# Moving the query projection, its sum of squares and its scaling forward in each step of a one-core attention and expert kernel

## The chip, the core and the metric

The kernel runs on one core of one Trainium2 chip. The metric is the device time of one execution in microseconds (us). The engines are PE (TensorE, with PEld for its weight loads), DVE (VectorE), ACT (ScalarE), POOL (GpSimd) and SP (SyncE); each works through its own list of instructions in the order in which the kernel writes them, and semaphores tie the lists together.

## What is computed

The reference is one gated block of a Flamingo-like model: a self and cross attention, then a mixture of experts. Cut to what matters here:

```python
ln_out = _ln(hidden_states, ln_w, ln_b)
q  = _ln(_fp8_linear_pertensor(ln_out, wq,  ...).reshape(b, s, g, hpg, d), qln_w, qln_b)
qx = _ln(_fp8_linear_pertensor(ln_out, wqx, ...).reshape(b, s, g, hpg, d), qxln_w, qxln_b)
k, v   = ...            # from ln_out, k normalised like q
kx, vx = ...            # from the context, kx normalised
core = _gqa(q, k, v)    # softmax(q k^T / sqrt(d)) v
xout = _gqa(qx, kx, vx)
catq = _div_clamp_fp8(concatenate([core, xout]), proj_smooth)
x = x + tanh(g_xattn) * einsum(catq, wproj) * scale
x = x + tanh(g_ffn) * moe(layernorm(x))      # 64 experts, 6 per token, and a shared expert
```

There are 4 batches of 256 tokens, 8 groups of 2 query heads of 128, a self and a cross part.

## The kernel before

The attention runs in 32 *subs* (`NSUB`), one for each pair of a group and a batch. A loop over `i` from 0 to 33 is written out once in each engine's program, and holds three subs at a time: `s0 = sub(i)` is being projected, `s1 = sub(i - 1)` is in its softmax, `s2 = sub(i - 2)` is being finished. A step is one pass of that loop. Each sub has four rows of work, r = 0 to 3: self heads 0 and 1, cross heads 0 and 1.

What one row passes through: `scores(s, r)` (PE, line 1531, six matmuls into one of two halves of `s_ps`), `maxes` (DVE, L1117), `exps` (ACT, L798), `recip` (DVE, L1122), `p_norm` (POOL, L543), `fill_pT` (PE, L1540, transposes the weights), `evac_pT` (DVE, L1128). `fill_pv` (PE, L1550) multiplies a pair of rows with the values, `y_of` (ACT, L812) takes that out, `magic` and `round_cat` quantise it (DVE L1134 to L1140, POOL L550 and L553), `fill_op` (PE, L1564) applies the output weights, `add_acc` (DVE, L1151) adds up.

What the queries of the next sub pass through in the same step: `project_q` (PE, L1487, 16 matmuls into both banks of `proj_ps`), `squares_q` (ACT, L740, into `sq`), `sums` (DVE, L1083, `sq` to `ss`), `rstd_q` (POOL, L524 and L528), `scaled_q` (DVE, L1103, `proj_ps` to `q_tok`), `fill_Tq` (PE, L1501), `evac_Tq`, `q_hi` (ACT, L761, L783), `qk_lo` (DVE, L1113), and then the scores of the next step. `project_q` writes over the keys' projection, so it waits for `scaled_kv` (DVE, L1092, `k_tok`). Keys are turned by `fill_Tk` (PE, L1513) in the steps with even i alone.

The order of work is written by hand: each engine's loop body lists its calls. PE's step is: `project_kv`, `fill_pT(s2, 3)`, `fill_Tq(s1, 1)`, weights, `scores` 0 and 1, `fill_pv(s2, 1)`, weights, `scores` 2 and `project_q`, `fill_pT` 0 and 1, weights, `fill_Tk` (even i), `fill_op`, `scores` 3, `fill_pv(s1, 0)`, `fill_Tq(s0, 0)`, `fill_pT` 2, `fill_Tk` (even i). "Weights" are turned and split pieces of the weights of the next groups (`weight_fills`, L1408, L1410, L1578 on PE; L1028, L1031, L1042, L1071 on DVE); of every 8 steps those with i mod 8 of 0, 2, 3, 6 and 7 have them, the last group none in 6 and 7; those of 0, 6 and 7 are the large ones (`WQ`, `KV`) and stand ahead of `project_q` among other places. The aux bank that a fill uses comes free when the fill two places before it has been taken out (`pe_free`).

Of the kernel before, what the change touches and what calls it, by code (L numbers as in the profile page):

```python
# [5 lines left out]
def flamingo_kernel(nc: bass.Bass, t: dict, out: bass.AP):  # L6
# [38 lines left out]
    with ctx:  # L45
# [256 lines left out]
        def sub(a):  # L302
            return Sub(a) if 0 <= a < NSUB else None

        def kv_at(i):

            n, t = (i + 1) // 2, 1 - i % 2
            return (n, t) if n < NU else None

        def kv_seq(n, t):  # L310

            return 0 if (n, t) == (0, 0) else 4 * n + 2 * t - 1

        def q_seq(a):
            return min(2 * a + 2, 2 * NSUB - 1)

        def weight_fills(i, slot):


            j, at = i // 8, i % 8  # L320
            nxt = j + 1 < G // 2
            if at == 6 and nxt:
                return [("KV", c, x, j + 1) for c, x in {1: KV_ORDER[0:1], 2: KV_ORDER[1:3], 3: KV_ORDER[3:4]}[slot]]
            if at == 7 and nxt:
                return {2: [("WQ", 0, 2 * j + 2)], 3: [("WQ", 1, 2 * j + 2)]}.get(slot, [])
            if j < G // 2 and at in (0, 2, 3) and slot < 3:
                return [{0: ("WQ", slot - 1, 2 * j + 1), 2: ("WP", slot - 1, 2 * j), 3: ("WP", slot - 1, 2 * j + 1)}[at]]
            return []
# [611 lines left out]
        def _(dve):  # L940
# [135 lines left out]
            def weights_lo(i, slot):  # L1076
                for kind, a, *at in weight_fills(i, slot):
                    {"KV": kv_lo, "WQ": wq_lo, "WP": wp_lo}[kind](a, *at)
# [19 lines left out]
            def scaled_q(s):  # L1098

                dve.wait_ge(rstd_ready, q_seq(s.a) + 1)  # L1100
                if s.a > 0:
                    dve.wait_ge(aux_filled, Fill("TX", s.a - 1).filled)
                nc.vector.tensor_tensor(  # L1103
                    q_tok[:, :, :].rearrange("p x (a d) -> p x a d", d=D),
                    proj_ps[:, :, :].rearrange("p x (a d) -> p x a d", d=D),
                    rstd[:, 4:12].rearrange("p (x a) -> p x a", x=2).unsqueeze(3).to_broadcast([P, 2, 4, D]),
                    ALU.mult).then_inc(qk_normed, 1)
# [35 lines left out]
            def add_acc(s):  # L1143

                f = Fill("O", s.a)
                dve.wait_ge(aux_filled, f.filled)
                dst = acc[:, TPB * s.b:TPB * (s.b + 1), :].rearrange("p a b -> p (a b)")
                if s.g == 0:
                    ins = nc.vector.tensor_copy(dst, aux_ps[:, f.bank, :])
                else:  # L1150
                    ins = nc.vector.tensor_tensor(dst, aux_ps[:, f.bank, :], dst, ALU.add)  # L1151
                ins.then_inc(aux_free[f.bank], 1)
# [72 lines left out]
            for i in range(NSUB + MAXLAG):  # L1225
                s0, s1, s2, kv = sub(i), sub(i - 1), sub(i - 2), kv_at(i)
                if kv:
                    sums(kv_seq(*kv), 4)
                if i == 0:
                    quant_less(2)  # L1230
                if s1:
                    maxes(s1, 0)
                weights_lo(i, 1)
                if s1:
                    maxes(s1, 1)
                    qk_lo(s1.a, "TX")
                    recip(s1, 0)
                if kv:
                    scaled_kv(*kv)
                if s1:  # L1240
                    recip(s1, 1)
                if s2:
                    magic(s2, 1)
                if i == NSUB + 1:
                    logits_less_max(0, *early)
                weights_lo(i, 2)
                if s1:
                    maxes(s1, 2)
                    evac_pT(s1, 0)
                if i == 0:  # L1250
                    quant_exponents(3)
                    quant_round(3)
                    quant_less(3)
                if s0:
                    sums(q_seq(s0.a), 8)
                if s1:
                    evac_pT(s1, 1)
                weights_lo(i, 3)
                if i >= 3:
                    add_acc(sub(i - 3))  # L1260
                if s1:
                    maxes(s1, 3)
                    recip(s1, 2)
                if s0:
                    scaled_q(s0)
                if s1:
                    recip(s1, 3)
                if i in (NSUB - 1, NSUB):
                    x1_norm(i - NSUB + 1)
                if s0 and s0.gi == 0:  # L1270
                    qk_lo(s0.n, "TKs")
                if s1:
                    evac_pT(s1, 2)
                    magic(s1, 0)
                if s0:
                    qk_lo(s0.a, "TQ")
                if s0 and s0.gi == 0:
                    qk_lo(s0.n, "TKx")
                if s1:
                    evac_pT(s1, 3)  # L1280
                if i == NSUB - 4:

                    dve.wait_ge(gate_ready, 1)
                    link(nc.vector.tensor_scalar(gate[:, 1:2], gate[:, 0:1], scal[:, 4:5], scal[:, 5:6],
                                                 ALU.mult, ALU.mult))
                if i in (NSUB - 4, NSUB - 2, NSUB):
                    wait_sum((i - NSUB + 4) // 2)
                    x1_stats((i - NSUB + 4) // 2)
# [93 lines left out]
        def _(pe):  # L1382
# [93 lines left out]
            def project_q(s):  # L1476

                seq = q_seq(s.a)
                if s.b == 0:
                    wait_drained(("WQ", 0, s.g), ("WQ", 1, s.g))  # L1480
                wait(pe, qk_normed, seq)
                wait(pe, v_ready, min(s.a + 2, 2 * NU))
                for t in range(TPB):
                    for x in range(2):
                        for c in range(HC):
                            for part in range(2):
                                ins = nc.tensor.matmul(proj_ps[:, t, x * 256:(x + 1) * 256],  # L1487
                                                       xq[:, s.b, 3 * x, c, t * P:(t + 1) * P],
                                                       wqT[:, s.gi, part, c, x * 256:(x + 1) * 256],
                                                       start=(c == 0 and part == 0), stop=(c == HC - 1 and part == 1))  # L1490
                ins.then_inc(proj_done, 1)
# [90 lines left out]
            def fill_weights(i, slot):  # L1582
                for kind, a, *at in weight_fills(i, slot):
                    {"KV": fill_kv, "WQ": fill_wq, "WP": fill_wp}[kind](a, *at)
# [32 lines left out]
            for i in range(NSUB + MAXLAG):  # L1617
                s0, s1, s2, kv = sub(i), sub(i - 1), sub(i - 2), kv_at(i)
                if kv:
                    project_kv(*kv)  # L1620
                if s2:
                    fill_pT(s2, 3)
                if s1:
                    fill_Tq(s1, 1)
                fill_weights(i, 1)
                if s1:
                    scores(s1, 0)
                    scores(s1, 1)
                if i == NSUB + 1:
                    fill_fT(2)  # L1630
                if s2:
                    fill_pv(s2, 1)
                if i == NSUB + 1:
                    router_logits(0)
                    router_logits(1)
                fill_weights(i, 2)
                if s1:
                    scores(s1, 2)
                if s0:
                    project_q(s0)  # L1640
                if s1:
                    fill_pT(s1, 0)
                    fill_pT(s1, 1)
                fill_weights(i, 3)
                if s0 and s0.gi == 0:
                    fill_Tk(s0.n, 0)
                if i >= 3:
                    fill_op(sub(i - 3))
                if s1:
                    scores(s1, 3)  # L1650
                if s1:
                    fill_pv(s1, 0)
                if s0:
                    fill_Tq(s0, 0)
                if s1:
                    fill_pT(s1, 2)
                if s0 and s0.gi == 0:
                    fill_Tk(s0.n, 1)
                if i == NSUB:
                    fill_fT(0)  # L1660
                    fill_fT(1)
# [167 lines left out]
```

## Time and profile before

| | |
|---|---|
| median of 3 runs | 798.06 us (796.53 to 799.0) |
| the profiled execution | 796.67 us, of which the span is 794.9 us |
| PE matmul busy | 717.0 us, 90% of the span |
| PE weight load busy | 584.5 us, 74% |
| DVE, ACT, POOL busy | 604.7 us (76%), 466.3 us (59%), 448.1 us (56%) |
| mean granted TensorE clock | 0.989 of full speed |

The span is the time from the first to the last instruction; 1.8 us of the execution lie around it. The attention loop fills the span from about 43 us to 610 us; after it come the router and the experts. Engine times say how long an engine was at work, not whether anybody waited for it: for that the waits and the order of time of one step have to be read. A matmul row's length includes the time that its result takes to come through, so two neighbouring rows of PE overlap.

### The profile page before, as it was taken

How to read it: one execution, taken by the hardware profiler on the slowest of the kernel's cores; microseconds unless marked ns; L12 is line 12 of the kernel's file. 1: busy time of each engine (PE TensorE's matmuls, PEld its weight loads, DVE VectorE, ACT ScalarE, POOL GpSimd, SP SyncE). 2: the span in 40 equal slices, each digit the busy share in tenths (PEclk: the TensorE clock that was granted, in tenths of full speed). 3: DMA queues.
4: the chain of work that ended last, by engine and by line, in shares of the span. 5: the costliest groups of instructions: out<-in, count | busy, mean ns of one | idle time of the engine just before them, and what ended most of it. 6: DMA issues, size and time to landing. Idle time of an engine off the chain costs nothing.

```text
span 794.9 us, 15421 instructions
## 1 busy us (share of the span) xinstructions
PE 717.0 (90%) x4913; PEld 584.5 (74%) x4913; DVE 604.7 (76%) x1286; ACT 466.3 (59%) x1179; POOL 448.1 (56%) x585
## 2 busy tenths in 40 slices
PE   3748899899999989999998999998978799999996
PEld 3646787778888778888886878877856666777775
DVE  6867888788898869788887888888888783454444
ACT  5646867677686766768677676866655232222221
POOL 2425777566767756677776667776866315222220
PEclk9979999999999999999999999999999999999999
DMA  6310100100001010001001010000002015666661
GB/s 186 113 54 1 33 23 1 54 28 28 1 27 29 1 54 28 27 1 28 28 2 52 3 34 2 27 1 2 1 1 61 21 48 148 192 194 190 189 186 54
DMA packets 44479, 42.76 MB, mean 54 GB/s; under 512 B 3717, under 2 KB 43386, under 8 KB 44410
## 3 DMA queue, kind: packets, MB, share of 16 engines
q1 hardware_dynamic: 41706, 36.61, 15.1%
q0 software_dynamic: 1536, 5.28, 2.5%
q8 instruction: 36, 0.59, 0.3%
q14 instruction: 33, 0.27, 0.1%
q10 hardware_dynamic: 1168, 0.01, 0.1%
HBM read 39.52 MB, written 2.37 MB: 53 GB/s over the span
## 4 chain that ended last, share of the span: by engine, by line
PE 63%; DVE 18%; ACT 7%; issue 6%; POOL 4%; ACTq 1%; DMA 0%; POOLq 0%; DVEq 0%
PE out_ps L1760 8%; PE s_ps L1531 7%; PE proj_ps L1487 6%; PE pT_ps L1540 6%; PE proj_ps L1472 6%; PE aux_ps L1550 5%; PE aux_ps L1564 5%; DVE q_tok L1103 5%; PE aux_ps L1501 4%; PE proj_ps L1463 4%; POOL rstd L528 3%; PE work_ps L1752 3%; DVE ss L1083 2%; PE work_ps L1774 2%; PE aux_ps L1408 2%
## 5 line engine op out<-in xcount | busy, mean ns | idle before, releaser
L543 POOL TENSOR_SCALAR p_sb<-p_sb,psum_row 128x256 f32<-128x256 f32 x256 | 125.5, 507 | 67.6 <-DVE psum_row L1122 66.3
L798 ACT ACTIVATE p_sb<-s_ps,negmax 128x256 f32<-128x256 f32 x256 | 118.5, 473 | 64.0 <-DVE negmax L1117 62.8
L1550 PE MATMUL aux_ps<-pT_sb,v_sb 128*128 128x512 f32 x256 | 120.7, 593 | 4.0 <-DVE pT_sb L1128 4.0
L1531 PE MATMUL s_ps<-kT,qT 128*128 128x256 f32 x768 | 112.3, 289 | 8.2 <-DVE qT L1113 4.6
L1128 DVE COPY pT_sb<-pT_ps 128x512 f32<-128x512 f32 x128 | 87.6, 685 | 41.2 <-PE pT_ps L1540 40.5
L550 POOL TENSOR_TENSOR y_bf<-y_bf,mg_bf 128x512 bf16<-128x512 bf16 x64 | 85.9, 1342 | 58.4 <-DVE mg_bf L1140 58.3
L1531 PEld LDWEIGHTS s_ps<-kT,qT 128*128 128x128 f32 x768 | 97.6, 190 | 18.3 <-issue 18.3
L1117 DVE TENSOR_REDUCE negmax<-s_ps 128x2 f32<-128x512 f32 x128 | 86.4, 683 | 5.9 <-PE s_ps L1531 5.6
L528 POOL TENSOR_TENSOR rstd<-var,minus_half 128x8 f32<-128x8 f32 (+1 forms) x64 | 85.7, 1339 | 5.3
L553 POOL TENSOR_TENSOR catq<-y_bf,mg_bf 128x512 fp32r<-128x512 bf16 x64 | 79.6, 1243 | 5.0
L1564 PE MATMUL aux_ps<-wpT,catq 128*128 128x256 f32 x512 | 69.1, 288 | 5.9 <-DVE wkvT L1031 4.8
L1760 PE MATMUL out_ps<-eo,onehot 128*128 128x256 f32 x512 | 72.7, 293 | 0.6 <-ACT eo L910 0.6
L1540 PE MATMUL pT_ps<-ident,p_sb 128*128 128x128 f32 x512 | 71.9, 273 | 0.9 <-POOL p_sb L543 0.7
L1760 PEld LDWEIGHTS out_ps<-eo,onehot 128*128 128x128 f32 x512 | 64.8, 189 | 9.6 <-issue 8.3
L1487 PE MATMUL proj_ps<-wqT,xq 128*128 128x256 f32 x512 | 67.2, 284 | 4.0 <-DVE k_tok L1092 4.0
L1550 PEld LDWEIGHTS aux_ps<-pT_sb,v_sb 128*128 128x128 f32 x256 | 44.0, 190 | 35.4 <-issue 35.4
L1564 PEld LDWEIGHTS aux_ps<-wpT,catq 128*128 128x128 f32 x512 | 63.2, 190 | 6.8 <-DVE wkvT L1031 5.5
L1487 PEld LDWEIGHTS proj_ps<-wqT,xq 128*128 128x128 f32 x512 | 63.8, 191 | 4.3 <-issue 4.3
L1540 PEld LDWEIGHTS pT_ps<-ident,p_sb 128*128 128x128 f32 x512 | 59.4, 140 | 6.6 <-POOL p_sb L543 2.5
L761 ACT ACTIVATE qk_f<-aux_ps,vec 128x512 f32<-128x512 f32 x64 | 49.9, 780 | 23.4 <-PE aux_ps L1501 20.9
L634 POOL DMA_INDIRECT gx<-rows_dram,idx_cur x28 | 28.5, 1019 | 62.0 <-DVE w_slot L1332 54.3
L1501 PEld LDWEIGHTS aux_ps<-ident,q_tok 128*128 128x128 f32 x256 | 28.7, 142 | 46.4 <-DVE q_tok L1103 46.3
(188 smaller groups left out, 1394.9 us busy)
## 6 DMA issues: line engine op xcount, KB each, us to landing
w_up_a<-in_L_ffn_gate_up_proj SPq DMA_DIRECT2D x16, 384.0 KB, 3.5
w_up_b<-in_L_ffn_gate_up_proj SPq DMA_DIRECT2D x16, 384.0 KB, 3.6
wp_raw<-in_L_xattn_wproj SPq DMA_DIRECT2D x16, 256.0 KB, 2.9
w_down_a<-in_L_ffn_down_proj SPq DMA_DIRECT2D x16, 192.0 KB, 3.7
w_down_b<-in_L_ffn_down_proj SPq DMA_DIRECT2D x16, 192.0 KB, 3.6
w_raw<-in_L_xattn_w_kv_x SPq DMA_DIRECT2D x8, 256.0 KB, 4.6
w_raw<-in_L_xattn_wq SPq DMA_DIRECT2D x7, 256.0 KB, 2.7
w_raw<-in_L_xattn_wqx SPq DMA_DIRECT2D x7, 256.0 KB, 3.0
```

The costliest lines, as they stand in the source:

```text
L528: nc.gpsimd.tensor_tensor(rstd[:, at], var8[:, at], minus_half[:, 0:w], ALU.pow).then_inc(rstd_ready, 1)
L543: ins = nc.gpsimd.tensor_scalar(p_sb[:, r, st, :], p_sb[:, r, st, :], rsum[:, r, st:st + 1], 1.0, ALU.mult, ALU.mult)
L550: nc.gpsimd.tensor_tensor(yc_bf[:, ty, :], yc_bf[:, ty, :], mg_bf[:, ty, :], ALU.add).then_inc(catq_ready, 1)
L798: ins = nc.scalar.activation(p_sb[:, r, st, :], s_ps[:, r % 2, st, :], ACT.Exp, bias=negmax[:, r, st:st + 1], accum_out=psum_row[:, r, st: ...
L1117: nc.vector.tensor_reduce(negmax[:, r, :], s_ps[:, r % 2, :, :], AX.X, ALU.max, negate=True).then_inc(max_ready, 1)
L1128: nc.vector.tensor_copy(pT_sb[:, r // 2, r % 2, :, :], pT_ps[:, r % 2, :, :]).then_inc(pT_ready, 1)
L1487: ins = nc.tensor.matmul(proj_ps[:, t, x * 256:(x + 1) * 256], xq[:, s.b, 3 * x, c, t * P:(t + 1) * P], wqT[:, s.gi, part, c, x * 256:(x + ...
L1531: ins = nc.tensor.matmul(s_ps[:, k % 2, st, :], qT[:, a, ty, h, st * P:(st + 1) * P], kT[:, b, ty, s.gi, :], start=(i == 0), stop=(i == 2))
L1540: ins = nc.tensor.transpose(pT_ps[:, r % 2, tt, st * P:(st + 1) * P], p_sb[:, r, st, tt * P:(tt + 1) * P], ident[:, :])
L1550: ins = nc.tensor.matmul(aux_ps[:, f.bank, :], v_sb[:, (2 * s.n + tt) % VRING, ty, s.gi, :], pT_sb[:, ty, :, tt, :], start=(tt == 0), stop ...
L1564: ins = nc.tensor.matmul(aux_ps[:, f.bank, tt * H:(tt + 1) * H], catq[:, s.gi, blk, tt * P:(tt + 1) * P], wpT[:, s.gi, part, blk, :], star ...
L1760: ins = nc.tensor.matmul(out_ps[:, n, :], onehot[:, u % 2, n * P:(n + 1) * P], eo[:, part, :], start=False, stop=False, skip_group_check=True)
```

## The change

On PE `project_q` goes ahead of `scores(s1, 2)`. On DVE `sums` for the queries goes ahead of `maxes(s1, 2)` and `evac_pT(s1, 0)` (but in the first step, which has no s1), and `scaled_q` goes ahead of `maxes(s1, 3)` and `recip(s1, 2)`. ACT's, POOL's and SP's programs stay as they are. No instruction is added or taken away.

```diff
@@ VectorE, in the loop over i
                 weights_lo(i, 2)
+                if s0 and i > 0:
+                    sums(q_seq(s0.a), 8)
                 if s1:
                     maxes(s1, 2)
                     evac_pT(s1, 0)
...
-                if s0:
+                if i == 0:
                     sums(q_seq(s0.a), 8)
                 if s1:
                     evac_pT(s1, 1)
                 weights_lo(i, 3)
                 if i >= 3:
                     add_acc(sub(i - 3))
+                if s0:
+                    scaled_q(s0)
                 if s1:
                     maxes(s1, 3)
                     recip(s1, 2)
-                if s0:
-                    scaled_q(s0)
-                if s1:
                     recip(s1, 3)
@@ PE, in the loop over i
                 fill_weights(i, 2)
-                if s1:
-                    scores(s1, 2)
                 if s0:
                     project_q(s0)
+                if s1:
+                    scores(s1, 2)
                 if s1:
                     fill_pT(s1, 0)
                     fill_pT(s1, 1)
```

PE in the step i = 5, before, from `scores` 0 and 1 to `fill_pT` 2 (x12 are the scores of two rows; `s_ps` are scores, `proj_ps` the query projection, `pT_ps` turned softmax weights):

```order
L1531 MATMUL s_ps<-kT,qT 128x256 x12
L1550 MATMUL aux_ps<-pT_sb,v_sb 128x512 x2
L1531 MATMUL s_ps<-kT,qT 128x256 x6
L1487 MATMUL proj_ps<-wqT,xq 128x256 x16
L1540 MATMUL pT_ps<-ident,p_sb 128x128 x8
L1564 MATMUL aux_ps<-wpT,catq 128x256 x16
L1531 MATMUL s_ps<-kT,qT 128x256 x6
L1550 MATMUL aux_ps<-pT_sb,v_sb 128x512 x2
L1501 MATMUL aux_ps<-ident,q_tok 128x128 x4
L1540 MATMUL pT_ps<-ident,p_sb 128x128 x4
```

and now (the lines of PE's program have moved down by one):

```order
L1532 MATMUL s_ps<-kT,qT 128x256 x12
L1551 MATMUL aux_ps<-pT_sb,v_sb 128x512 x2
L1488 MATMUL proj_ps<-wqT,xq 128x256 x16
L1532 MATMUL s_ps<-kT,qT 128x256 x6
L1541 MATMUL pT_ps<-ident,p_sb 128x128 x8
L1565 MATMUL aux_ps<-wpT,catq 128x256 x16
L1532 MATMUL s_ps<-kT,qT 128x256 x6
L1551 MATMUL aux_ps<-pT_sb,v_sb 128x512 x2
L1502 MATMUL aux_ps<-ident,q_tok 128x128 x4
L1541 MATMUL pT_ps<-ident,p_sb 128x128 x4
```

The query projection has changed places with the third scores; all else on PE keeps its place.

DVE in the same step, before, from the third maxima to the fourth `recip` (`psum_row`); `negmax` are the maxima, `ss` the sums of squares, `q_tok` the scaled queries:

```order
L1117 TENSOR_REDUCE negmax<-s_ps 128x2
L1128 COPY pT_sb<-pT_ps 128x512
L1083 TENSOR_REDUCE ss<-sq 128x8
L1128 COPY pT_sb<-pT_ps 128x512
L1149 COPY acc<-aux_ps 128x512
L1117 TENSOR_REDUCE negmax<-s_ps 128x2
L1122 RECIPROCAL psum_row<-psum_row 128x2
L1103 TENSOR_TENSOR q_tok<-proj_ps,rstd 128x1024
L1122 RECIPROCAL psum_row<-psum_row 128x2
```

and now, over the same stretch:

```order
L1083 TENSOR_REDUCE ss<-sq 128x8
L1117 TENSOR_REDUCE negmax<-s_ps 128x2
L1128 COPY pT_sb<-pT_ps 128x512 x2
L1149 COPY acc<-aux_ps 128x512
L1103 TENSOR_TENSOR q_tok<-proj_ps,rstd 128x1024
L1117 TENSOR_REDUCE negmax<-s_ps 128x2
L1122 RECIPROCAL psum_row<-psum_row 128x2 x2
```

The sums stand ahead of the third maxima and of both copies, and the scaled queries ahead of the fourth maxima and of the third reciprocal.

## Rows read from the trace of the kernel before

**Rows 1.** Busy time by stretch: us, each engine busy (instructions), granted clock, DMA share, GB/s

```profile
75.00:600.00 525.00, 496.65 (x3379) 413.90 (x3378) 441.30 (x854) 370.47 (x929) 366.21 (x481) 1.00 0.07 21
```

**Rows 2.** Waits of PE and PEld, 75 to 600 us: total us, times, longest

```profile
PE aux_ps L1501 <- DVE q_tok L1103: 12.1, 30, 0.7
...
PEld aux_ps L1501 <- DVE q_tok L1103: 36.9, 30, 1.6
```

**Rows 3.** Order of time, step i = 13 (odd, without weights): start us, us, engine, instruction

```profile
270.38 0.69 DVE L1092 TENSOR_TENSOR k_tok<-proj_ps,rstd 128x512 f32<-128x512 f32 x1
270.48 0.95 PE L1531 MATMUL s_ps<-kT,qT 128*128 128x256 f32 x6
...
271.27 2.05 PE L1487 MATMUL proj_ps<-wqT,xq 128*128 128x256 f32 x16
...
272.95 0.68 DVE L1117 TENSOR_REDUCE negmax<-s_ps 128x2 f32<-128x512 f32 x1
...
273.36 1.03 ACT L740 ACTIVATE sq<-proj_ps 128x1024 f32<-128x1024 f32 x1 [1.48 <-PE proj_ps L1487]
273.80 0.69 DVE L1128 COPY pT_sb<-pT_ps 128x512 f32<-128x512 f32 x1 [0.17 <-PE pT_ps L1540]
273.95 2.16 PE L1564 MATMUL aux_ps<-wpT,catq 128*128 128x256 f32 x16
...
274.42 1.22 DVE L1083 TENSOR_REDUCE ss<-sq 128x8 f32<-128x1024 f32 x1
...
275.56 0.68 DVE L1128 COPY pT_sb<-pT_ps 128x512 f32<-128x512 f32 x1
...
276.12 1.65 POOL L528 TENSOR_TENSOR rstd<-var,minus_half 128x8 f32<-128x8 f32 x1
276.15 0.69 DVE L1151 TENSOR_TENSOR acc<-aux_ps,acc 128x512 f32<-128x512 f32 x1
...
276.85 0.69 DVE L1117 TENSOR_REDUCE negmax<-s_ps 128x2 f32<-128x512 f32 x1
...
277.81 1.23 DVE L1103 TENSOR_TENSOR q_tok<-proj_ps,rstd 128x1024 f32<-128x1024 f32 x1 [0.20 <-POOL rstd L528]
...
279.09 0.65 PE L1501 MATMUL aux_ps<-ident,q_tok 128*128 128x128 f32 x4 [0.56 <-DVE q_tok L1103]
...
279.58 0.60 PE L1540 MATMUL pT_ps<-ident,p_sb 128*128 128x128 f32 x4
```

**Rows 4.** Order of time, step i = 15 (odd, with weights ahead of the third scores)

```profile
308.58 0.69 DVE L1092 TENSOR_TENSOR k_tok<-proj_ps,rstd 128x512 f32<-128x512 f32 x1
...
309.29 0.96 PE L1531 MATMUL s_ps<-kT,qT 128*128 128x256 f32 x6
...
314.98 0.87 DVE L1042 SCALAR_TENSOR_TENSOR wqT<-aux_ps,wscale,wqT 128x256 fp32r<-128x256 f32 x2
...
317.18 0.16 DVE L1122 RECIPROCAL psum_row<-psum_row 128x2 f32<-128x2 f32 x1
...
317.54 0.93 POOL L543 TENSOR_SCALAR p_sb<-p_sb,psum_row 128x256 f32<-128x256 f32 x2 [0.94 <-DVE psum_row L1122]
...
319.00 0.60 PE L1540 MATMUL pT_ps<-ident,p_sb 128*128 128x128 f32 x4
```

**Rows 5.** Order of time, step i = 12 (even, without weights)

```profile
253.74 0.69 DVE L1092 TENSOR_TENSOR k_tok<-proj_ps,rstd 128x512 f32<-128x512 f32 x1
...
260.61 0.69 DVE L1117 TENSOR_REDUCE negmax<-s_ps 128x2 f32<-128x512 f32 x1
...
262.32 0.84 ACT L812 ACTIVATE y_bf<-aux_ps,rvec 128x256 bf16<-128x256 f32 x2
...
263.47 0.60 PE L1513 MATMUL aux_ps<-ident,k_tok 128*128 128x128 f32 x4
```

**Rows 6.** Order of time, step i = 14: PE's longest wait ahead of `fill_op`

```profile
295.89 2.18 PE L1564 MATMUL aux_ps<-wpT,catq 128*128 128x256 f32 x16 [1.59 <-DVE wkvT L1031]
```

**Rows 7.** Busy time of PE by stretch, before the loop's first scores: us, PE busy, clock

```profile
48.00:55.00 7.00, 0.00 (x0) 0.72 0.00 0
```

More of the change, by code:

```diff
@@ L1636, in _ @@
                 fill_weights(i, 2)
+                if s0:
+                    project_q(s0)
                 if s1:
                     scores(s1, 2)
-                if s0:
-                    project_q(s0)
                 if s1:
```

## The prediction

> **What bounds the kernel now.** I read the busy times by stretch first, then the waits, then one step in order of time. In the loop from 75 to 600 us PE's matmul rows cover 496.65 of 525 us, more than any other engine's; DVE follows with 441.30 [rows 1]. So PE sets the pace, and all that a change of order can gain is PE's idle time, 28.35 us by those rows. The waits say where the largest repeated piece of it lies: `fill_Tq` waits for the scaled queries 30 times, for 12.1 us by the matmul rows and 36.9 us by the weight loads [rows 2]. That is the stall which this change reaches: `q_tok` would come sooner.
>
> In order of time one sees what stands before that stall [rows 3]: project_q 271.27, squares 273.36, sums 274.42, then a copy, `add_acc` 276.15, the fourth maxima 276.85, and `q_tok` at 277.81, where POOL's `rstd` came last by 0.20 us. `fill_Tq` follows at 279.09, `fill_pT` 2 at 279.58. PE's idle time before `fill_Tq` is 0.56 us here.
>
> The Trainium skill (Perfetto Trace Analysis, Identifying the Most-Contended Engine) says that matmul busy time misjudges PE's headroom and weight-load busy time should be taken. By that the loop would have 525 less 413.90 us, 111 us, open and not 28; the faster rival below could then go further. The sum of this change does not turn on it.
>
> **PE: project_q ahead of the third scores.** project_q must wait for `k_tok`, since it writes the same bank. In step 13 `k_tok` ends at 271.07, while PE is free at 270.48, where the third scores now start [rows 3]. The least delay from DVE to PE is that of `q_tok`: it ends at 279.04, and PE starts at 279.09, so 0.05 us. The projection can start at 271.12, only 0.15 us sooner than before. The 0.79 us between 270.48 and 271.27 were filled by the scores; now PE idles for 0.64 us, and the scores follow the projection. So in such a step the change buys 0.15 us for the queries and pays 0.64 us on PE. In step 15, where large weight pieces stand ahead, `k_tok` ends at 309.27 and PE is free at 309.29: there the projection does come forward by the length of the scores, and starts at 309.32 [rows 4].
>
> **DVE: sums ahead of the third maxima and the two copies.** Before, DVE did the third maxima (272.95) and a copy (273.80) while ACT squared [rows 3]. Now these stand behind the sums, whose input is not there yet. DVE rows that follow each other without a wait start 0.07 us before the end of the one ahead (273.80 + 0.69 against 274.42); I use lengths less 0.07 as steps.
>
> From the start of the projection in step 13 on, by the lengths of rows 3:
> - squares +2.09 (271.27 to 273.36), sums +1.06 more (273.36 to 274.42): +3.15
> - third maxima behind the sums (1.22 - 0.07): +4.30
> - copies 0 and 1 (0.61, 0.62 apart): +4.91, +5.53
> - `add_acc` +6.14. Its input is not late: `fill_op` started at 273.95 and `add_acc` at 276.15; shifted by PE's 0.64 us that is 276.79, and +6.14 is 277.26. DVE, not PE, now sets this.
> - `q_tok` +6.76, or 277.88. `rstd` ends 3.35 us after the sums start (274.42 to 276.12 + 1.65), 277.62, in time. So `q_tok` starts 0.07 us later than before, though it was moved past two instructions: all that they gave up was spent ahead.
>
> **DVE: scaled queries ahead of the fourth maxima and the third reciprocal.** Behind `q_tok` (1.23 - 0.07) come the fourth maxima at +7.92 and the reciprocal of row 2 at +8.54. POOL starts its `p_norm` 0.36 us after a reciprocal (317.18 to 317.54) and takes 0.93 us for the pair [rows 4]; with 0.05 us to PE, `fill_pT` 2 starts at +9.89 or so: 281.0 instead of 279.58, **1.43 us late** [rows 3]. `fill_Tq` is done by then (279.09 + 0.49), so PE stands idle for about 1.4 us in front of `fill_pT` 2, which before followed at once. Everything behind it on PE, first of all `project_kv` and with it the next `k_tok`, moves by this amount, so it recurs in each step.
>
> **Even steps.** There the second `fill_Tk` follows; its aux bank comes free with `y_of`, which ends 2.55 us after the fourth maxima start (260.61 to 262.32 + 0.84) [rows 5]. `k_tok` ends at 254.43, the projection starts at 254.48, the maxima at 262.40, `y_of` ends at 264.95, `fill_Tk` starts at 265.01 with 0.06 us for the release, instead of 263.47: **1.54 us late**.
>
> **Steps with large weights ahead.** In step 15 the same walk from 309.32, with 0.80 us for the piece that DVE splits ahead of `add_acc`, gives `fill_pT` 2 at 320.01 against 319.00, **1.0 us late** [rows 4]. Even ones get 0.1 us more, as above: 1.1. In steps like 14 `fill_op` waits for DVE's last weight piece, 1.59 us [rows 6]; that piece now stands behind the sums, both copies and the maxima, so the wait stays.
>
> **Sum.** Of the 31 steps with s0 and s1, 22 are like 12 or 13 (13 odd, 9 even; I count the eight with the small output-weight pieces among them, as these pieces are short), 9 like 15 (3 odd, 6 even): 13 x 1.43 + 9 x 1.54 + 3 x 1.0 + 6 x 1.1 = 42.1 us. Before and after the loop nothing is moved. ACT, POOL and SP have the same lists and only wait longer; no DMA is moved, and the weight loads of the next groups are asked for by PE's fills, each of which comes later along with its readers. 796.67 + 42.1 gives **839 us**; the profiled execution lies 1.4 us under the median of the runs.
>
> Bounds of what no row shows: POOL to PE I set at 0.05 us; at 0.3 us a step costs 0.25 us more, 8 us in all. If DVE to PE took 0.15 us, as in 271.07 to 271.27 where the scores hid it, 3 us more. On the other side the next step may take some of the delay back, if `k_tok` hangs on something that is not late, at most about half of it: 21 us less.
>
> **Rivals.**
> - *Partly taken back (0.10):* `k_tok` of the next step follows the keys' projection and the softmax of the step before together; if half of the shift were slack there, 818 to 826 us. Against it: both start behind `fill_pT` 2.
> - *Longer (0.09):* the scores of the next step wait for `y_of`, `evac_Tq` and `qk_lo` in ACT's order, all behind the fourth maxima, and lose another 0.5 us: 839 + 16 = 855 us.
> - *Only PE's bubble counts (0.03):* if the DVE order cost nothing, 22 x 0.64 = 14 us are lost on PE and the 12.1 us before `fill_Tq` won back: about 799 us, no change.
> - *Faster (0.05):* the stall before `fill_Tq` goes and nothing takes its place: 796.67 - 12.1 = 785 us, by the weight loads down to 760 [rows 2]. This decides if `fill_pT` 2 is not late, that is if the third reciprocal comes no later than 1.4 us sooner than I put it. For it: `q_tok` is the wait named most. Against it: DVE would have to start the sums 1.4 us sooner, and their input is made by PE and ACT in 3.15 us from a start that `k_tok` holds. Here the change would do what its words say; in 22 steps I expect the projection to be ahead in order but not in time.
> - *Clock (0.02):* with PE idle for 7 us before the loop's first scores the granted clock is 0.72 on average, between 1.2 and 2.4 GHz [rows 7]; in the loop it is 1.00 [rows 1], with idle pieces of up to 1.59 us [rows 6]. The new ones are no longer. If 5% of the loop fell to the lower level, 26 us more: 865 us. The Trainium skill (TensorE: Matmul & The Clock Gate, What's actually happening) has the array throttled by default and released by activity; the two rows agree, and by that rule idling is what would bring it about.
>
> **Numbers.** My forecast has 0.71, the rivals 0.29 as given. A difference of 0.3% is about what a measurement of this kernel can tell from no change. Faster 0.05, the same 0.03, slower 0.92. The range reaches from the middle of the first rival to just past the second, 822 to 858 us, and leaves out the rest.
>
> **What would show it.** Right: the waits list has `fill_pT` 2 (L1541) waiting for POOL's `p_sb` about once in each step and for 25 us or more in all, project_q waiting for `k_tok` about 0.6 us in some 20 steps, and DVE's sums waiting for ACT's squares; `fill_Tq` waits little. PE's busy time is unchanged, and DVE has more idle time. Wrong: no wait at `fill_pT` 2, or a step length that stays at what it was; then the walk down DVE's list is what failed.

## The result and the profile after

The changed kernel takes 841.01 us (median of 4 runs, 838.83 to 844.33) against 798.53 us: a ratio of 1.054 (95% interval 1.0499 to 1.058), 42 us slower. In its profiled execution the span is 837.0 us against 794.9 us, 42.1 us longer. From the scaled queries of the first step to those of the last it is 582.04 us against 541.46 us: 40.6 of the 42.1 us lie in the 31 steps of the loop, 1.0 to 1.6 us in each.

The busy times, in a window as much longer as the loop has become (columns as in [rows 1]):

```profile
75.00:640.00 565.00, 508.64 (x3386) 417.61 (x3386) 437.66 (x854) 365.70 (x931) 365.52 (x481) 1.00 0.06 19
```

PE and DVE work through the same instructions in 40 us more. By these rows PE's idle time has doubled, from 28.35 us [rows 1] to 56.36 us. The other 12 us of the 40 are covered by PE's rows themselves (508.64 us against 496.65), though no matmul was added and the prediction had PE's busy time unchanged. Rows that overlapped a neighbour before now stand beside idle time, and that would lengthen what they cover; no run shows it by itself. PE's longest waits from 75 to 640 us:

```profile
PE pT_ps L1541 <- POOL p_sb L543: 31.0, 33, 1.1
PE proj_ps L1488 <- DVE k_tok L1092: 10.5, 20, 2.9
PE aux_ps L1565 <- DVE wkvT L1031: 6.2, 3, 2.1
...
PE aux_ps L1551 <- DVE pT_sb L1128: 2.3, 3, 1.5
...
PE aux_ps L1502 <- DVE q_tok L1103: 0.8, 1, 0.8
```

and two of DVE's:

```profile
DVE ss L1083 <- ACT sq L740: 33.2, 29, 1.4
DVE psum_row L1122 <- ACT p_sb L798: 32.2, 32, 1.0
```

The wait that the change is about is gone: 12.1 us [rows 2] have become 0.8. Two others have come: the third softmax row's turn (L1541) waits for POOL, and the projection (L1488) for the scaled keys. The wait of `fill_op` for a weight piece (L1565), which was there before, has grown from 1.59 us [rows 6] to 2.07 us in each of three steps. On DVE the sums now wait for ACT's squares, where before DVE had the maxima and a copy to do. The fourth reciprocal's wait (L1122) is new too, since the scaled queries no longer stand ahead of it; outside the loop's last steps no wait of PE goes back to it.

Step 13, in order of time, as in [rows 3]:

```profile
287.47 0.69 DVE L1092 TENSOR_TENSOR k_tok<-proj_ps,rstd 128x512 f32<-128x512 f32 x1
...
288.21 2.16 PE L1488 MATMUL proj_ps<-wqT,xq 128*128 128x256 f32 x16 [0.49 <-DVE k_tok L1092]
...
290.41 1.02 ACT L740 ACTIVATE sq<-proj_ps 128x1024 f32<-128x1024 f32 x1 [1.45 <-PE proj_ps L1488]
...
291.47 1.22 DVE L1083 TENSOR_REDUCE ss<-sq 128x8 f32<-128x1024 f32 x1 [1.36 <-ACT sq L740]
...
292.60 0.68 DVE L1117 TENSOR_REDUCE negmax<-s_ps 128x2 f32<-128x512 f32 x1
...
293.20 1.28 DVE L1128 COPY pT_sb<-pT_ps 128x512 f32<-128x512 f32 x2
...
294.40 0.68 DVE L1151 TENSOR_TENSOR acc<-aux_ps,acc 128x512 f32<-128x512 f32 x1
...
295.00 1.22 DVE L1103 TENSOR_TENSOR q_tok<-proj_ps,rstd 128x1024 f32<-128x1024 f32 x1
296.13 0.68 DVE L1117 TENSOR_REDUCE negmax<-s_ps 128x2 f32<-128x512 f32 x1
296.42 0.60 PE L1502 MATMUL aux_ps<-ident,q_tok 128*128 128x128 f32 x4
296.72 0.15 DVE L1122 RECIPROCAL psum_row<-psum_row 128x2 f32<-128x2 f32 x1
...
297.09 0.93 POOL L543 TENSOR_SCALAR p_sb<-p_sb,psum_row 128x256 f32<-128x256 f32 x2 [2.26 <-DVE psum_row L1122]
...
298.07 0.66 PE L1541 MATMUL pT_ps<-ident,p_sb 128*128 128x128 f32 x4 [1.05 <-POOL p_sb L543]
```

From the start of the projection: sums +3.26 us (the prediction had +3.15), third maxima +4.39 (+4.30), first copy +4.99 (+4.91), accumulation +6.19 (+6.14), scaled queries +6.79 (+6.76), fourth maxima +7.92 (+7.92), third turn +9.86 (+9.89).

### The profile page after: what moved, and what is told of

Same layout as the page of the kernel before. It is cut to its first block, busy times and chain, and to the rows that moved or that the text cites. A ratio compares the mean times of both kernels' runs of the same rounds, so it can differ in the third digit from the quotient of the medians.

```text
span 837.0 us, 15421 instructions
## 1 busy us (share of the span) xinstructions
PE 731.0 (87%) x4913; PEld 589.4 (70%) x4913; DVE 601.0 (72%) x1286; ACT 460.4 (55%) x1179; POOL 447.9 (54%) x585
## 4 chain that ended last, share of the span: by engine, by line
PE 47%; DVE 25%; ACT 11%; issue 10%; POOL 5%; ACTq 1%; DMA 0%; DVEq 0%; POOLq 0%
PE out_ps L1761 8%; PE proj_ps L1488 8%; DVE negmax L1117 7%; PE proj_ps L1473 5%; DVE q_tok L1103 4%; DVE pT_sb L1128 4%; ACT sq L740 4%; PE pT_ps L1541 3%; PE proj_ps L1464 3%; PE aux_ps L1551 3%; POOL p_sb L543 3%; PE work_ps L1753 3%; PE s_ps L1532 3%; PE work_ps L1775 2%; DVE acc L1151 2%
## 5 line engine op out<-in xcount | busy, mean ns | idle before, releaser
L1532 PE MATMUL s_ps<-kT,qT 128*128 128x256 f32 x768 | 110.1, 286 | 1.4 <-issue 1.1
L550 POOL TENSOR_TENSOR y_bf<-y_bf,mg_bf 128x512 bf16<-128x512 bf16 x64 | 86.0, 1344 | 45.8 <-DVE mg_bf L1140 45.7
L1541 PE MATMUL pT_ps<-ident,p_sb 128*128 128x128 f32 x512 | 74.0, 276 | 32.4 <-POOL p_sb L543 32.3
L1128 DVE COPY pT_sb<-pT_ps 128x512 f32<-128x512 f32 x128 | 84.9, 684 | 21.8 <-PE pT_ps L1541 20.1
L1541 PEld LDWEIGHTS pT_ps<-ident,p_sb 128*128 128x128 f32 x512 | 57.8, 140 | 46.0 <-POOL p_sb L543 42.0
L1083 DVE TENSOR_REDUCE ss<-sq 128x8 f32<-128x1024 f32 (+1 forms) x64 | 60.6, 947 | 38.7 <-ACT sq L740 37.5
L1488 PE MATMUL proj_ps<-wqT,xq 128*128 128x256 f32 x512 | 71.0, 293 | 18.5 <-DVE k_tok L1092 16.9
L1488 PEld LDWEIGHTS proj_ps<-wqT,xq 128*128 128x128 f32 x512 | 64.5, 194 | 31.6 <-DVE k_tok L1092 19.0
L1565 PE MATMUL aux_ps<-wpT,catq 128*128 128x256 f32 x512 | 69.1, 288 | 7.4 <-DVE wkvT L1031 6.2
L1565 PEld LDWEIGHTS aux_ps<-wpT,catq 128*128 128x128 f32 x512 | 63.2, 190 | 8.3 <-DVE wkvT L1031 6.9
L910 ACT ACTIVATE eo<-work_ps,w_slot 128x256 fp32r<-128x256 f32 x32 | 15.1, 473 | 80.8 <-PE work_ps L1775 80.8
```

Source lines behind the costliest of these rows:

```text
L550: nc.gpsimd.tensor_tensor(yc_bf[:, ty, :], yc_bf[:, ty, :], mg_bf[:, ty, :], ALU.add).then_inc(catq_ready, 1)
L1128: nc.vector.tensor_copy(pT_sb[:, r // 2, r % 2, :, :], pT_ps[:, r % 2, :, :]).then_inc(pT_ready, 1)
L1532: ins = nc.tensor.matmul(s_ps[:, k % 2, st, :], qT[:, a, ty, h, st * P:(st + 1) * P], kT[:, b, ty, s.gi, :], start=(i == 0), stop=(i == 2))
L1541: ins = nc.tensor.transpose(pT_ps[:, r % 2, tt, st * P:(st + 1) * P], p_sb[:, r, st, tt * P:(tt + 1) * P], ident[:, :])
L1565: ins = nc.tensor.matmul(aux_ps[:, f.bank, tt * H:(tt + 1) * H], catq[:, s.gi, blk, tt * P:(tt + 1) * P], wpT[:, s.gi, part, blk, :], star ...
```

## The experiments

**The three parts one by one, and the two of DVE together.** All start from the kernel before. First PE's part:

```diff
                 fill_weights(i, 2)
-                if s1:
-                    scores(s1, 2)
                 if s0:
                     project_q(s0)
+                if s1:
+                    scores(s1, 2)
```

> The kernel before with the change on PE alone: the query projection ahead of the third scores, DVE as before. My theory (each engine's list is worked off in order; PE's part costs the bubble in front of the projection and makes the third maxima, and behind them the sums, about 0.8 us later): in the 22 steps where the scaled keys hold the projection about 0.7 us each, in the 9 others 0.1 us, 16 us in all, about 814 us. Rival 'the bubble in front of the projection is the whole cause': about 841 us. Rival 'the three parts of the change add up to it': anything, but then the first three of these runs lose 42 us between them.

Measured: 816.65 us (815.88 to 817.65), ratio 1.0213 (1.0196 to 1.023), 17 us slower. PE's waits, 75 to 640 us:

```profile
PE aux_ps L1501 <- DVE q_tok L1103: 14.4, 31, 0.8
PE proj_ps L1487 <- DVE k_tok L1092: 11.3, 20, 3.1
```

The bubble (idle time of PE) in front of the projection is here in full, 20 times, as in the whole change, and the run loses 17 us; so it is not the cause of most of the 42 us. The wait for the scaled queries is no shorter than before.

Second, the sums alone:

```diff
                 weights_lo(i, 2)
+                if s0 and i > 0:
+                    sums(q_seq(s0.a), 8)
                 if s1:
                     maxes(s1, 2)
...
-                if s0:
+                if i == 0:
                     sums(q_seq(s0.a), 8)
```

> The kernel before with the sums of the queries ahead of the third maxima on DVE, nothing else. My theory: the maxima and both copies, which DVE did while ACT squared, now stand behind the sums, and the accumulation, the fourth maxima and the scaled queries come 0.8 to 1.1 us later in each of 31 steps: about 29 us, 827 us. Rival 'the bubble on PE is the whole cause': no change, 798 us. Rival 'the parts add up': see the first run.

Measured: 824.91 us (824.4 to 825.46), ratio 1.0319 (1.0302 to 1.0336), 26 us slower. PE's longest wait is now one for the second copy:

```profile
PE aux_ps L1552 <- DVE pT_sb L1128: 15.2, 25, 2.2
```

The two copies, pushed behind the sums, are late for `fill_pv`: the place at which PE feels it is not the one that I named (the scaled queries), while the size is close (26 us against 29).

Third, the scaled queries alone:

```diff
+                if s0:
+                    scaled_q(s0)
                 if s1:
                     maxes(s1, 3)
                     recip(s1, 2)
-                if s0:
-                    scaled_q(s0)
-                if s1:
                     recip(s1, 3)
```

> The kernel before with the scaled queries ahead of the fourth maxima and the third reciprocal on DVE, nothing else. My theory: the scaled queries cannot start sooner, as POOL's result for them is there only then, and the maxima and the reciprocal behind them make the third normalisation and the turn behind it 1.3 us late in 22 steps and 0.8 us in 9: about 37 us, 835 us. Rival 'the bubble on PE is the whole cause': no change, 798 us. Rival 'the scaled queries are what PE waits for, so sooner is faster': 785 to 795 us.

Measured: 841.22 us (836.81 to 843.14), ratio 1.0505 (1.0476 to 1.0535), 42 us slower: as much as the whole change, and 6 us more than I expected. PE's longest wait is that for the third turn, which is the mechanism:

```profile
PE pT_ps L1539 <- POOL p_sb L543: 33.3, 30, 1.2
```

Falls of the clock (below) are of the size of what I was off by: the profiled execution, 843.14 us, holds five in the loop, and in the three steps that can be held against like steps without one a fall costs 1.5 to 1.6 us. In step 13 `rstd` holds the scaled queries for 0.97 us after the accumulation, so moving them ahead of the maxima does not bring them forward by that much, while the maxima wait for all of it.

Fourth, both of DVE's parts without PE's:

> The kernel before with both changes on DVE, and PE as before. My theory: slower than the whole change, since the projection then never comes forward: 1.5 to 1.6 us in 22 steps and 1.8 us in 9, about 50 us, 848 us. So the three parts do not add up, and PE's part is worth a few us inside the whole. Rival 'the bubble on PE is the whole cause': 798 us. Rival 'the parts add up': 841 less what the first run loses, about 825 us.

Measured: 851.37 us (849.44 to 852.53), ratio 1.0648 (1.063 to 1.0666), 52 to 53 us slower. PE's waits:

```profile
PE pT_ps L1541 <- POOL p_sb L543: 30.0, 29, 1.1
PE aux_ps L1551 <- DVE pT_sb L1128: 14.6, 24, 2.2
```

The three parts cost 17, 26 and 42 us alone, 85 in sum, and 42 together. PE's part, which loses 17 us alone, wins 9 to 10 us inside the whole. Some 6 of these can be placed. In steps 14, 15 and 16, which have large weights ahead, the projection starts 2.12, 1.01 and 0.51 us after the scaled keys here and 1.32, 0.20 and 0.25 us after them in the whole change. Nine such steps come to 5.6 us; plain steps differ by under 0.2 us. The rest is of the size of the falls of the clock, of which this profile has five in the loop and that of the whole change one. The rival by which they add up has fallen, and so has the one that puts it all on PE's bubble.

**The third reciprocal ahead of the scaled queries**, all else as in the change:

```diff
+                if s1:
+                    recip(s1, 2)
                 if s0:
                     scaled_q(s0)
                 if s1:
                     maxes(s1, 3)
-                    recip(s1, 2)
                     recip(s1, 3)
```

> The whole change, but the reciprocal of the third row goes ahead of the scaled queries (accumulation, third reciprocal, scaled queries, fourth maxima, fourth reciprocal). My theory: the third normalisation then comes some 1.9 us sooner and PE no longer waits for it, which gives back 0.8 us in the 16 odd steps; in the 15 even ones the second turn of the keys hangs on the value rows of ACT, behind the fourth maxima, and gives nothing back: about 828 us, and PE's wait for POOL's normalised rows falls from 31 us to under 8 us. Rival 'PE waits there only because all of DVE is late': 841 us, and the same wait.

Measured: 837.46 us (835.22 to 838.31), ratio 1.0484 (1.0456 to 1.0512) against 1.054 for the change: the intervals overlap, and the medians lie 3.5 us apart instead of 13. PE's waits, 75 to 640 us:

```profile
PE aux_ps L1515 <- ACT y_bf L812: 17.2, 15, 1.2
...
PE s_ps L1533 <- issue: 8.5, 13, 1.0
PE aux_ps L1566 <- DVE wkvT L1031: 6.2, 3, 2.1
PE aux_ps L1410 <- ACT y_bf L812: 3.5, 3, 1.2
PE pT_ps L1542 <- POOL p_sb L543: 2.4, 3, 1.9
```

The wait for POOL's row fell from 31.0 to 2.4 us, as expected, so the place of that reciprocal is what makes it. The even steps give nothing back, as expected too: 15 of them now wait for `y_of` (L812). The odd steps should have given back 0.8 us each. Steps 7, 15 and 23 do (0.8 to 0.9); in twelve of the others the scores of the next step wait, for 8.2 of the 8.5 us above, and only 0.1 to 0.5 us is won where no fall of the clock blurs it. The profile names no releaser for these waits, but the rows behind step 13 show one, first here, then in the whole change:

```profile
298.97 1.16 POOL L550 TENSOR_TENSOR y_bf<-y_bf,mg_bf 128x512 bf16<-128x512 bf16 x1 [0.56 <-DVE mg_bf L1140]
...
299.10 1.57 DVE L1113 TENSOR_TENSOR qT<-qk_f,qT 128x512 fp32r<-128x512 f32 x1 [0.22 <-ACT qT L783]
...
300.77 1.67 PE L1533 MATMUL s_ps<-kT,qT 128*128 128x256 f32 x12 [0.34 <-issue]
```

```profile
300.23 0.69 DVE L1113 TENSOR_TENSOR qT<-qk_f,qT 128x512 fp32r<-128x512 f32 x1
300.40 1.53 POOL L550 TENSOR_TENSOR y_bf<-y_bf,mg_bf 128x512 bf16<-128x512 bf16 x1 [1.21 <-DVE mg_bf L1140]
```

In each of these waits the scores start 0.10 us after DVE's split of the queries (`qk_lo`, L1113) ends, and that split takes 1.56 to 1.68 us instead of 0.69. POOL's first pass of `round_cat` (L550) now begins ahead of it; in the whole change it began behind it, and then POOL's row was the longer one. With a split of 0.69 us in those steps, some 7 to 8 us more would have come back, about 13 in all (an estimate from these rows; it was not run). Falls of the clock hide part of what was won: three steps of this profile hold one and are 0.9 to 1.4 us longer than their like. Without these the loop has become 5.6 us shorter than that of the whole change, with them 2.2.

**Three kernels that fill the stall instead.** They start from the kernel before. f1 puts the third turn ahead of the scaled queries' turn on PE, f2 does that and takes the third reciprocal ahead of the fourth maxima on DVE, f3 does only the latter:

```diff
@@ PE (f1, f2)
+                if s1:
+                    fill_pT(s1, 2)
                 if s0:
                     fill_Tq(s0, 0)
-                if s1:
-                    fill_pT(s1, 2)
@@ VectorE (f2, f3)
                 if s1:
-                    maxes(s1, 3)
                     recip(s1, 2)
+                    maxes(s1, 3)
                 if s0:
                     scaled_q(s0)
```

> The kernel before with the turn of the third softmax row ahead of the turn of the scaled queries on PE, nothing else. My theory: PE uses its stall in front of the scaled queries for the turn where the normalised row is ready, 0.3 us in the 13 odd steps without large weights, nothing in the others: about 794 us against 798. Rival 'the normalised row comes too late everywhere': 798 us or slower.

Measured: 804.33 us (803.84 to 807.7), ratio 1.0085 (1.0061 to 1.0108): slower, a miss. In the profile the time from the scaled queries of an even step to the next is mostly 0.77 us longer than before, and that from an odd one mostly 0.2 us shorter. The even step 12 of f1:

```profile
265.36 0.66 PE L1540 MATMUL pT_ps<-ident,p_sb 128*128 128x128 f32 x4 [0.28 <-POOL p_sb L543]
...
265.85 0.60 PE L1501 MATMUL aux_ps<-ident,q_tok 128*128 128x128 f32 x4
...
267.96 1.43 DVE L1113 TENSOR_TENSOR qT<-qk_f,qT 128x512 fp32r<-128x512 f32 x1 [0.36 <-ACT qT L783]
...
269.32 1.65 DVE L1113 TENSOR_TENSOR kT<-qk_f,kT 128x512 fp32r<-128x512 f32 x1
...
271.71 1.96 PE L1550 MATMUL aux_ps<-pT_sb,v_sb 128*128 128x512 f32 x4 [0.17 <-DVE pT_sb L1128]
...
274.05 0.95 PE L1531 MATMUL s_ps<-kT,qT 128*128 128x256 f32 x6 [0.39 <-DVE qT L1113]
```

POOL's row is ready as late as the scaled queries, so nothing is won; the queries' turn comes half a microsecond later, and the values and the third scores of the next step wait for it. DVE's two splits behind it (L1113) also take 1.43 and 1.65 us, where in step 12 before they took 0.69 and 1.35: POOL's pass (L550) again begins ahead of the first, as in 30 of the 31 steps of f1.

> As f1, and on DVE the third reciprocal goes ahead of the fourth maxima. My theory: the normalised row is then ready when PE comes to it in nearly every step, the turn of 0.44 us fills the stall in front of the scaled queries (0.26 to 0.56 us by the matmul rows, some 0.4 us in PE's pace), and 31 steps gain 0.3 to 0.4 us: about 787 us, faster than both kernels. Rival 'the time is given back by the next wait': 795 us or more.

Measured: 790.23 us (789.13 to 790.93), ratio 0.9893 (0.9875 to 0.9911): 8.5 us **faster than the kernel before**, clear of the interval though short of the 11 expected, and 51 us faster than the change. The wait for the scaled queries is not in PE's list, and that for POOL's row comes to 5.6 us in 17 times. Its step 13:

```profile
275.76 0.15 DVE L1122 RECIPROCAL psum_row<-psum_row 128x2 f32<-128x2 f32 x1
...
276.87 0.93 POOL L543 TENSOR_SCALAR p_sb<-p_sb,psum_row 128x256 f32<-128x256 f32 x2
...
277.86 0.66 PE L1540 MATMUL pT_ps<-ident,p_sb 128*128 128x128 f32 x4 [0.33 <-POOL p_sb L543]
...
278.35 0.60 PE L1501 MATMUL aux_ps<-ident,q_tok 128*128 128x128 f32 x4
```

The reciprocal is early, but in such a step POOL has `rstd` to make first, so 0.33 us of wait is left; the turn then lies where PE stood idle.

> The kernel before with the third reciprocal ahead of the fourth maxima on DVE, PE as before. My theory: no change, 798 us, as the turn stands behind the scaled queries on PE, and those do not come sooner. Rival 'the third reciprocal is on the path': 790 us.

Measured: 797.33 us (796.59 to 798.72), ratio 0.9989 (0.9976 to 1.0001): no change, as expected. The reciprocal alone is worth nothing, PE's order alone is worth less than nothing, both together win.

The last of this group does f1 in odd steps alone (`if s1 and i % 2` ahead of `fill_Tq`, `if s1 and i % 2 == 0` behind it):

> As f1, but the third turn goes ahead of the turn of the scaled queries in the odd steps alone; the even ones stay as before. My theory of why f1 was slower: in even steps the scaled queries' turn comes 0.5 us later, and ACT, which must take out and split queries and keys one after the other there, hands the lateness to the next step's scores and values, 0.77 us a step, while odd steps gain 0.2 us. So the odd steps alone: 16 x 0.2 = 3 us faster than before, about 795 us. Rival 'the turn of the scaled queries must not move at all': 798 us or slower.

Measured: 795.45 us (794.0 to 796.54), ratio 0.9962 (0.9946 to 0.9979): the 3 us expected, or 3.6 by the medians. In the profile the time behind odd steps is mostly 0.2 us shorter and that behind even ones as before, so f1's loss lies in the even steps.

**Is the clock part of it?** In the profiled run with the scaled queries alone the granted clock fell to 0.50 five times in the loop (leaving aside its start, where PE idles for 7 us [rows 7]). Four falls stand behind PE's two waits for the scaled queries and for the third row. The fifth stands behind a wait of 2.15 us for the split of the queries in step 31, which the kernel before has as well. One of the four, in stretches of 1 us (PE busy, clock), and PE's rows at that place:

```profile
409.00:410.00 1.00, 0.49 (x2) 1.00 0.00 0
410.00:411.00 1.00, 0.66 (x4) 1.00 0.00 0
411.00:412.00 1.00, 0.10 (x1) 1.00 0.03 8
412.00:413.00 1.00, 1.00 (x6) 0.53 0.00 0
413.00:414.00 1.00, 1.00 (x7) 0.50 0.00 0
414.00:415.00 1.00, 1.00 (x5) 0.50 0.00 0
415.00:416.00 1.00, 1.00 (x5) 0.76 0.00 0
```

```profile
410.10 0.66 PE L1500 MATMUL aux_ps<-ident,q_tok 128*128 128x128 f32 x4 [0.61 <-DVE q_tok L1103]
411.90 1.01 PE L1539 MATMUL pT_ps<-ident,p_sb 128*128 128x128 f32 x4 [1.15 <-POOL p_sb L543]
```

PE idled 0.61 and 1.15 us around one short turn, then ran at 1.2 GHz for some 3.5 us; this step is 2.77 us longer than before, where its like without a fall are 1.20 longer. Two kernels fill the second wait, the one from the scaled queries alone, the other from the whole change:

```diff
+                if s1 and s0:
+                    pe.wait_ge(pT_ready, s1.m + 1)
+                    for k in range(6):
+                        nc.tensor.transpose(pT_ps[:, 0, 0, (k % 2) * P:(k % 2 + 1) * P], ident[:, :], ident[:, :])
                 if s1:
                     fill_pT(s1, 2)
```

> As the run with the scaled queries ahead alone (841 us), and PE turns the unit matrix six times (0.66 us) into the bank that the third turn is about to overwrite, in the wait ahead of that turn. In that run the granted clock fell to half for 3 to 4 us in four steps of the loop, each time behind the two waits of PE in front of the turn of the scaled queries and of the third softmax row. Clock theory: with the wait filled the clock stays up in the loop, the mean over the span rises from 0.978 to 0.985 or more, and the time is that of the waits alone, about 835 us. Rival 'the clock's falls have another cause': 841 us or slightly more, with falls as before.

Measured: 836.92 us (834.8 to 839.11), ratio 1.0472 (1.0446 to 1.0498) against 1.0505 before; the intervals overlap. In the profile the four falls behind the two waits are gone, though only the second wait was filled. The one that is left stands in step 31, behind the wait of 2.15 us that nothing fills. The mean clock is 0.984, a little under the 0.985 that I asked for. The medians lie 4.3 us apart, about three falls. So the wait that was filled had its part in those falls; that they make the whole difference in time is not shown.

> The whole change with the same six turns of the unit matrix in the wait ahead of the third turn. Clock theory: the falls take some 2 us of the 42 that the change costs; 838 to 839 us, with a spread between its runs smaller than that of the change (838.8 to 844.3), and a mean clock of 0.987 in all. Rival: 841 us and the same spread.

Measured: 840.65 us (838.57 to 844.6), ratio 1.0534 (1.0506 to 1.0562): no change and the same spread; the rival holds. The mean clocks of its five runs go from 0.977 to 0.987, and the fastest has the highest. In the change's runs it is alike: 838.83 us at 0.987, 844.33 us at 0.970. But runs of 840.65 and 844.6 us have nearly the same mean clock (0.977 and 0.978), so falls of the clock make up a part of the spread at most, and filling this wait does not end them. In both profiled executions, which are the fastest of their kernels, the one fall in the loop stands in the step i = 1, where the projection had waited 2.43 us for the scaled keys. Where the others fall in the slower executions was not profiled and stays open.

## Why the prediction was right

- **Project_q is held by the scaled keys: right.** It starts 0.05 us after `k_tok` ends in step 13, and waits 20 times for 10.5 us; I had put 0.64 us to a step, 19 of the waits are 0.29 to 0.50 and one is 2.86.
- **DVE's list sets the time from there: right**, to 0.1 us at each instruction of step 13 (above), and the runs with one part each show the two pushes separately: 26 us for the sums, 42 us for the scaled queries. The parts do not add up because PE's idle time only changes its place. The projection's 11.3 us, the copies' 15.2 and the third turn's 33.3 stand in one run each. In the whole, the step goes by DVE's list from the scaled keys on, and the copies' wait is down to 2.3 us beside the projection's 10.5. This is my reading of the waits; no run takes it apart further.
- **The third turn is late: right.** 33 waits of up to 1.1 us, 31 of them third turns, 31.0 us in all; the run with the reciprocal ahead took them to 2.4.
- **Even steps hang on `y_of`: right**, and seen openly once the turn's own wait was taken away: 17.2 us in 15 steps. In the change itself the third turn covers it, and no wait for `y_of` is left there to see.
- **Sum: 42.1 us predicted, 42.1 us between the two profiled spans, 42.5 us between the medians.** That the sum meets it so closely is luck, since its terms do not. From one step's scaled queries to the next the delay is 1.48 to 1.59 us behind plain even steps (1.54 predicted) but for one of 1.13, and 1.23 to 1.34 behind most plain odd ones (1.43). Behind steps 5, 13 and 21 it is only 1.04 to 1.07, although the walk through step 13 came out to 0.1 us: the next step has large weights ahead, and there the projection itself comes 0.8 us forward. It is 1.15 behind steps like 15 (1.0), 1.16 behind those with i mod 8 of 6, and 1.5 behind those of 0 (1.1 for both). Twelve plain odd steps together (the thirteenth lies behind the last scaled queries) are 2.6 us less than predicted, nine plain even ones 0.5 us less, the six with weights 1.4 us more, the three like 15 0.4 us more. The 1.2 us between the scaled queries of steps 0 and 1, where the projection waits 2.43 us, were not in the sum at all. The median of the changed kernel also holds falls of the clock: 838.83 us is its fastest run.
- **The clock: wrong in its premise, small in its effect.** I held that no new idle stretch was longer than what the kernel before has, and put that at 1.59 us [rows 6]. But the kernel before already waits 2.40 and 2.15 us in steps 29 and 31 of its loop, without a fall in its profiled execution, and the new waits reach 2.07, 2.43 and 2.86 us. The one fall in the loop of the change's profile stands behind the 2.43 us; in the run with the scaled queries alone falls came behind pieces of 0.61 and 1.15 us. What further falls cost the change is at most what lies between the 838.8 us of its fastest run and the 844.3 us of its slowest. The Trainium skill's rule (TensorE: Matmul & The Clock Gate, What's actually happening) that the array is throttled unless activity releases it agrees with the fall shown above, where the clock went to 0.50 behind three microseconds in which PE was busy for 0.49, 0.66 and 0.10 us.
- The faster rival asked that the third turn not be late. f2 shows what it takes: the turn's reciprocal ahead of the maxima, and the turn itself ahead of the queries' on PE. It won 8.5 us, nearer to the 12.1 us of the stall by the matmul rows than to the 36.9 us by the weight loads [rows 2].

## What to carry to other kernels

Moving a producer forward in an engine's list is worth only what its own input allows; what it is moved past is pushed back by its whole length, wait included, and one of those passed may be the next thing that somebody waits for. Walk the list of the engine once with the durations of the trace, from the event that really holds the first moved instruction. Here the stall was better filled, with work that is ready by then, than chased at its source. This took one reciprocal and one turn, each of which does nothing or harm without the other. And the durations of the trace hold for the order in which they were taken: the split of 0.69 us became one of 1.4 to 1.6 us once POOL's pass began ahead of it.

## What the runs showed of the hardware

The granted clock fell to the lower level behind idle pieces of PE as short as 0.61 and 1.15 us, with a turn of 0.66 us between them, in some steps of a kernel and not in others that look the same, and stayed there for 3 to 4 us with PE busy throughout. The length of a single idle piece does not decide it. The same wait, at the same place of PE's unchanged program, was followed by no fall in the kernel before (clock 1.00 from 551 to 557 us) and by one to 0.50 in the profile with the third reciprocal alone:

```profile
553.57 0.94 PE L1531 MATMUL s_ps<-kT,qT 128*128 128x256 f32 x6 [2.40 <-DVE qT L1113]
```

```profile
552.90 1.16 PE L1531 MATMUL s_ps<-kT,qT 128*128 128x256 f32 x6 [2.41 <-DVE qT L1113]
```

DVE's split of the queries (L1113) and POOL's first pass of `round_cat` (L550) do not share the delay where they overlap: the one that began later took longer. Where DVE began first, in all 31 overlaps in the kernels before and after, the split took 0.68 to 0.69 us and POOL's pass 1.53 to 1.54. Where POOL began first, in 15 overlaps in the kernel with the third reciprocal ahead of the scaled queries, POOL's pass took 1.15 to 1.16 us and the split 1.56 to 1.68.
